# Five unread products on TensorE ahead of each group's transposed maxima

**Trace summary.** The page is one execution under the profiler, slowest core; times in us unless marked ns, Lnnn a source line. Parts: engine busy times, 40 slices in busy tenths (PEclk is TensorE's granted clock), DMA queues, the critical chain, the costliest instruction groups (busy, mean ns, idle before and its releaser), DMA issues.

```text
span 369.5 us, 7964 instructions
## 1 busy us (share of the span) xinstructions
PE 317.2 (86%) x2152; PEld 246.9 (67%) x2152; DVE 242.7 (66%) x925; ACT 164.2 (44%) x450; POOL 161.7 (44%) x192
## 2 busy tenths in 40 slices
PE   1787889979979888997999899859999999999920
PEld 1455546545644544754665799759999999999920
DVE  5774847975745584877445687658666666666566
ACT  2344344234453444431433666425566665555610
POOL 6201010737406210534527377776555555555571
PEclk9999999989999999997699999969999999999975
DMA  3990000100001000000034022233213222249038
GB/s 103 296 343 29 0 0 3 38 23 29 30 0 38 22 2 1 32 29 29 23 75 107 24 61 79 73 96 101 75 52 97 72 74 75 66 134 292 27 94 246
DMA packets 39035, 27.62 MB, mean 75 GB/s; under 512 B 4703, under 2 KB 35778, under 8 KB 38994
## 3 DMA queue, kind: packets, MB, share of 16 engines
q1 hardware_dynamic: 30450, 16.56, 17.0%
q0 software_dynamic: 4320, 8.47, 6.8%
q10 hardware_dynamic: 4224, 2.10, 1.9%
HBM read 15.95 MB, written 11.61 MB: 75 GB/s over the span
## 4 chain that ended last, share of the span: by engine, by line
PE 69%; DVE 11%; issue 7%; POOL 4%; ACT 3%; DMA 2%; DVEq 1%; SPq 0%; ACTq 0%; POOLq 0%
PE st L940 16%; PE pv L953 15%; PE pv L914 12%; PE wk L971 4%; PE st L1009 4%; PE wk L986 4%; PE st L1010 4%; PE wk L1025 2%; PE wk L1036 2%; POOL expert_results L484 2%; DMA spare<-expert_results 1%; PE wk L965 1%; POOL dispatched_rows L475 1%; DVE xn L671 1%; PE wk L994 1%
## 5 line engine op out<-in xcount | busy, mean ns | idle before, releaser
L576 ACT ACTIVATE hT<-st,b1T 128x128 f32<-128x128 f32 x284 | 81.1, 367 | 63.2 <-PE st L940 63.0
L475 POOL DMA_INDIRECT dispatched_rows<-rows,slot x64 | 63.2, 987 | 82.0 <-DVE slot L791 65.7
L484 POOL DMA_INDIRECT expert_results<-y_ring,xg x71 | 70.7, 995 | 54.7 <-DVE y_ring L636 47.7
L940 PE MATMUL st<-xgT,w_st 128*128 128x128 f32 x568 | 77.0, 279 | 3.8 <-DVE w_st L626 2.1
L953 PE MATMUL pv<-w_sb,hT 128*128 x568 | 75.7, 277 | 0.0
L540 ACT ACTIVATE prob<-st 128x512 f32<-128x512 f32 (+1 forms) x80 | 42.6, 532 | 74.2 <-PE st L1010 46.0
L914 PE MATMUL pv<-prob,V 128*65 128x512 f32 (+3 forms) x160 | 74.6, 549 | 0.0
L940 PEld LDWEIGHTS st<-xgT,w_st 128*128 128x128 f32 x568 | 70.4, 195 | 4.6 <-DVE w_st L626 2.7
L953 PEld LDWEIGHTS pv<-w_sb,hT 128*128 128x128 f32 x568 | 69.8, 194 | 0.0
L695 DVE TENSOR_REDUCE mpart<-wk 128x1 f32<-128x512 f32 (+2 forms) x80 | 45.8, 605 | 13.3 <-PE wk L989 7.4
L986 PE MATMUL wk<-k_hl,q_hi 128*128 128x512 f32 (+2 forms) x80 | 39.3, 529 | 3.9 <-DVE mpart L695 2.2
(11 more groups left out here) (176 smaller groups left out, 377.4 us busy)
## 6 DMA issues: line engine op xcount, KB each, us to landing
xg<-dispatched_rows SPq DMA_DIRECT2D x71, 65.0 KB, 2.2
w_sb<-in_L_ffn_w_dram SPq DMA_DIRECT2D x16, 256.0 KB, 6.1
xs_<-in_L_attn_x_dram SPq DMA_DIRECT2D x8, 256.0 KB, 5.4
out_dram<-xs_ ACTq DMA_DIRECT2D x8, 256.0 KB, 2.8
expert_results<-y_ring,xg POOLq DMA_INDIRECT x71
dispatched_rows<-rows,slot POOLq DMA_INDIRECT x64, 2.3
rows<-expert_results SPq DMA_DIRECT2D x4, 256.0 KB, 5.1
prob<-expert_results SPq DMA_DIRECT2D x4, 256.0 KB, 5.1
```

What stands on the lines that cost most here:

```text
L475: g.indirect_dma_start(out=disp, out_offset=bass.IndirectOffsetOnAxis(ap=slot[:, r, k, n:n + 1], axis=0), in_=rows[:, r, n, k, :], in_offs ...
L484: g.indirect_dma_start(out=ys, out_offset=bass.IndirectOffsetOnAxis(ap=goes_to[:, n % XG], axis=0), in_=y[:, n % UN, :], in_offset=None, b ...
L576: ins = a.activation(hT[:, k % HR, c * P:(c + 1) * P], h_ps[half][:, i * P:(i + 1) * P], ACT.Gelu, bias=b1T[:, bass.ds(e * FC + c, 1)])
L940: ins = t_.matmul(h_ps[half][:, i * P:(i + 1) * P], w1_st[:, k % WR, c * P:(c + 1) * P], xgT[:, k % XR], start=True, stop=True)
```

**Starting point.**

- median of 3 runs: 373.45 us (373.28 to 373.62)
- profiled execution: 371.31 us
- its span in the trace: 369.5 us
- mean granted TensorE clock: 0.953
- TensorE (PE) busy: 317.2 us, 86% of the span
- VectorE (DVE) busy: 242.7 us, 66%
- ScalarE (ACT) busy: 164.2 us, 44%
- GpSimd (POOL) busy: 161.7 us, 44%
- chain that ended last: PE 69%, DVE 11%, issue 7%, POOL 4%, ACT 3%

**Task.**

```python
def attention(x, w_qkv, w_out, b_out):            # x: layernormed (2, 2048, 128)
    q, k, v = split(einsum('bnd,ed->bne', x, w_qkv), 3)      # 64 numbers each
    sim = einsum('bid,bjd->bij', q, k) * 64 ** -0.5
    attn = softmax(where(causal, sim, -max))
    return einsum('bij,bjd->bid', attn, v) @ w_out.T + b_out

def ffn(x, gate_w, w1, b1, w2, b2):               # 8 experts, 128 -> 512 -> 128
    top_w, top_idx = top_k(x @ gate_w, 2)
    combine = scatter(softmax(top_w), top_idx)
    y = gelu(x @ w1[e] + b1[e]) @ w2[e] + b2[e]   # for the experts e of a token
    return sum over e of combine * y

x = x + attention(layernorm(x))
x = x + ffn(layernorm(x))
```

**Patch.** In stage MR, after the wait for the bank and ahead of the wait for the group's maxima, TensorE now executes five products of the identity with the group's 512 keys, written over one another into the whole bank. Nothing reads them; the transposed maxima then overwrite the part of the bank that is read. No wait, signal or order of stages is changed.

```diff
+    KEEP = 5
...
                 elif stage == "MR":
+                    for _ in range(KEEP):
+                        t_.matmul(ps[:, :], ident_r[:, :], k_hl[:, keys_of(G)], start=True, stop=True)
                     pe.wait_ge(mneg_ready, G + 1)
                     for t in range(GT):
                         ins = t_.matmul(ps[0:DH + 1, t * P:(t + 1) * P], mneg[:, t, 0:DH + 1], ident_r[:, :],
```

**Effect.** The edit saved 1.4% of the run time.

The changed kernel takes 368.23 us (median of 4 executions, 367.32 to 369.22) and the kernel before 373.45 us (373.28 to 373.62): 5.2 us less, ratio 0.9861 with a 95% interval of 0.9828 to 0.9893. The executions of one and the same kernel lie in groups up to 12 us apart (365.0 to 377.1 us for the kernel before), and their mean granted clocks differ with them (0.977 in the fastest, 0.940 to 0.946 in those above 373.6 us), so from here on all executions are counted and no ratio is used that keeps only those near the fastest.

The account below looks back on a forecast made before the run. It took TensorE to set the pace in attention (PE 69% of the chain that ended last). Four fifths of 6.7 us of low-clock cost, minus 0.7 us of overrun, gave 4.7 us less: 368.7 us, between 366.3 and 371.8.

Parts of the forecast that it names:

- The products fit into the waits: Waits before each group's transposed maxima: five products take about 1.35 us, mean wait 1.57 us, so most fits into idle time.
- 0.7 us of overrun: Only the two or three shortest waits (0.93 and 1.09 us) are overrun, estimated at 0.7 us in all.
- Both low stretches go: After the 2.4 us and 2.11 us waits, clocks of 0.82, then 0.77 and 0.68, return to full; they cost 6.7 us.
- The prediction's rival: Clock falls all the same, near-idle time remains, maxima pushed back some 0.4 us: about 376.5 us; slower given 0.08.
- the mark taken from one wait: Long waits, cut to about 1 us, lie under the 1.7 us that left the clock at full, so low stretches go.
- Four fifths of the low time reach the end: Work after both dips is TensorE's own and the experts' start follows, so 0.8 x 6.7 us reaches the end.
- The sum: Whole kernel: 0.8 x 6.7 - 0.7 = 4.7 us less, giving 368.7 us; 0.86 chance of faster.
- the first low stretch: After the 2.4 us wait ending near 78 us: granted clock 0.82 in one stretch, expected to return to full.

**Why the prediction was right.**

The changed kernel is faster mainly because TensorE's clock no longer falls after one wait, that for the last group's maxima: 3.7 of the 3.8 us between the two traces lie behind it. Before, TensorE stands idle there for 2.11 us, and the granted clock then falls to half, 1.2 in place of 2.4 GHz. With five products of 512 columns in the wait, 0.86 us of it remains, and the clock stays full. The time from the last group's transposed maxima to the first product of the experts goes with the clock in all eight traces, those of the two kernels and of four variants (the time at half clock is worked out from the granted clock of 1 us stretches):

| kernel of the trace | products in the last group's wait | half clock after it, us | stretch, us |
|---|---|---|---|
| before | none | 10.2 | 32.84 |
| before, again | none | 6.8 | 31.42 |
| products for the seven other groups | none | 6.8 | 31.57 |
| forty products of 8 columns | 5 of 8 columns | 10.2 | 33.04 |
| changed | 5 of 512 columns | 0 | 29.14 |
| changed, again | 5 of 512 columns | 0 | 29.16 |
| products for the last group alone | 5 of 512 columns | 0 | 29.06 |
| ten for the fourth group, five for the others | 5 of 512 columns | 0 | 29.14 |

The Trainium skill (TensorE: Matmul & The Clock Gate, section "What's actually happening") says that the clock is throttled by default and that activity releases it. The traces agree: after the last group's wait the clock falls with five products of 8 columns in it, and stays full with five of 512.

The length of the stretch follows the time at half clock whatever stands in the wait: 6.8 us of it add 2.3 to 2.4 us, 10.2 us add 3.7 to 3.9 us. That the products of 512 columns are what keeps the clock up rests on the split of four traces against four, which would come by chance in one of 70 cases, and on the variant with 8 columns. Judged by times, the fall may stay out without them too: four of 60 executions of the kernel before took 365.0 to 365.2 us, with a mean granted clock of 0.977, as quick as the quickest of the changed kernel (364.8 us, 0.978), though none of these was traced.

Point by point:

- *The products fit into the waits.* Right, and better than forecast. Five products were put at 1.35 us and took 1.4 to 1.7 us, and 0.7 us of overrun was set down for the shortest waits. Measured, the transposed maxima start 0.17 us later in the first group, 0.07 us in the second, and within 0.04 us, or earlier, in the next ones; at the last group the changed kernel is 0.16 us ahead. The overrun cost nothing that can be seen at the end.
- *Both low stretches go.* The prediction expected the clock to stay at full after the waits of 2.4 us (fourth group) and 2.11 us (last group). Half right. The low stretch after 171 us went. The one from 79.1 to 82.5 us stayed, at the same place, in both traces of the changed kernel: 1.1 us of the wait remained, and eight products of only 8 columns follow it. The prediction's rival, that the clock falls all the same because some idle time remains, was right here. The step that failed is the mark taken from one wait: 1.74 us had left the clock at full, so about 1 us should be safe. Yet 1.1 us was followed by a fall in both traces of the changed kernel, and 1.33 us in the second trace of the kernel before (at 31 us). The remaining idle time doesn't decide alone, since with the products of the last group left out the same 1.1 us and the same eight products were not followed by a fall.
- *Four fifths of the low time reach the end.* A little too much. Behind the last group's wait, the 10.2 us at half clock, 5.1 us of lost work, cost 32.84 - 29.14 = 3.7 us, or 0.72 of it. In the changed kernel, at full clock, the chain that ended last runs in this stretch through VectorE and GpSimd for part of the way (the layer norm of the rows ahead of their transposition at 179.2 us), and TensorE waits for them.
- *The sum.* 4.7 us less was forecast, 5.2 us was measured with 4 executions of each kernel (medians 368.23 and 373.45 us), and 4.4 us between the means of 12 and 35 (367.27 and 371.62 us). That it came out so well is partly luck. The forecast counted 0.8 x 1.7 = 1.4 us for the first low stretch, which did not go in the traces, and 0.4 us too much for the second; against that, 0.7 us of cost did not come. By the traces the right sum is 3.7 us after the last wait and 0.16 us from earlier. And the 373.45 us that it was taken from lie 1.8 us above the mean of the 35 later executions of the kernel before.

What stays open: whether the products ahead of the other groups bring anything. Without those of the last group the mean was 0.8 us under that of before, with an interval from 1.9 under to 0.4 over. After the second group's wait, left empty, the clock fell in one of three traces, and in none of the four with five products of 512 columns in it. After the fourth group's wait the clock fell in three of four traces with no products or narrow ones in it, and in two of three with five; with ten it stayed full in the only one. That is too few to tell.

**What to carry to other kernels.**

A wait of TensorE of about 2 us, ahead of work that it sets the pace of, can cost more than itself when the work after it runs at half clock: here 2.1 us of idle time was followed by up to 10.2 us at half clock and 3.7 us of loss. Five products of 512 columns that nothing reads, put into a bank that was already free, and together shorter than this wait, cost nothing that could be measured, and no fall followed this wait in four traces; with five of 8 columns it did. For the fourth group, where 1.1 us of the wait remained, the same five did not take the fall away, so no length of wait that is safe can be read from this case. Look for the one wait that needs them, and read their effect in the stretch of the trace behind it, since times of a few executions can all fall into one group.

**What was not expected of the hardware.**

- The same instructions give times up to 12 us apart: the kernel before ran from 365.0 to 377.1 us in 60 executions, the fastest with a mean granted clock of 0.977 and those above 373.6 us with 0.940 to 0.946. After the same wait of 2.4 us with nothing in it the clock fell in two traces of the kernel before and stayed full in one of a kernel that there has the same instructions. The Trainium skill (TensorE: Matmul & The Clock Gate, section "What's actually happening") says that the chip's look at activity runs freely and is not reset by a kernel's start; this fits, and no run here shows it directly.
- The start differs too, and the granted clock doesn't show it. In the kernel with ten products for the fourth group the query product of the second group (two instructions) took 2.05 in place of 1.10 us, about twice as long as in the changed kernel, as at half clock, and the first group's maxima were transposed at 25.84 and not at 22.61 us, while the clock column says 1.00 in both. The kernel with products for the seven other groups began as late (25.65 us). The changed kernel, then the one with ten products:

```profile
18.71 1.10 PE L972 MATMUL wk<-xT,wqT 128*128 128x512 f32 x2 [0.78 <-ACT xT L514]
```

```profile
20.12 2.05 PE L972 MATMUL wk<-xT,wqT 128*128 128x512 f32 x2 [0.78 <-ACT xT L514]
...
18.00:24.00 6.00, 5.22 (x13) 2.63 (x12) 2.90 (x7) 1.29 (x3) 0.00 (x0) 1.00 1.10 339
```
